# DLRM tower: the second tile's gram products set between the lookup products, two samples after each

**Profile.** The page is one execution under the profiler, slowest core; times in us unless marked ns, Lnnn a source line. Parts: engine busy times, 40 slices in busy tenths (PEclk is TensorE's granted clock), DMA queues, the critical chain, the costliest instruction groups (busy, mean ns, idle before and its releaser), DMA issues.

```text
span 389.8 us, 15565 instructions
## 1 busy us (share of the span) xinstructions
PE 340.1 (87%) x6320; PEld 316.6 (81%) x6320; DVE 293.1 (75%) x1157; ACT 148.9 (38%) x257; POOL 255.3 (65%) x263
## 2 busy tenths in 40 slices
PE   0387757899999999999999999999999999999857
PEld 0386646798899988898899989898889989999746
DVE  5499965999497959898597959796887959853241
ACT  2355035243414433343434342443334341444412
POOL 5777777778777787777777777767676777600000
PEclk9999997999999999999999999999999999999969
DMA  5957453232122421244113421243123312200000
GB/s 113 331 192 173 127 145 102 61 97 64 50 58 70 97 52 54 54 109 80 50 54 78 102 65 48 64 93 82 47 54 81 97 47 54 69 0 5 3 0 3
DMA packets 25401, 30.42 MB, mean 78 GB/s; under 512 B 7744, under 2 KB 19520, under 8 KB 25376
## 3 DMA queue, kind: packets, MB, share of 16 engines
q0 software_dynamic: 8192, 16.79, 16.0%
q1 hardware_dynamic: 14224, 11.10, 11.7%
q10 hardware_dynamic: 2960, 2.17, 2.2%
HBM read 30.03 MB, written 0.01 MB: 77 GB/s over the span
## 4 chain that ended last, share of the span: by engine, by line
PE 63%; DVE 21%; issue 6%; ACT 5%; DMA 3%; SPq 0%; ACTq 0%; DVEq 0%
PE tr_ps L361 26%; DVE onehot L523 16%; PE gram_ps L386 11%; PE tr_ps L372 6%; PE tower_ps L408 6%; PE tower_ps L409 4%; PE tower_ps L410 4%; DMA work<-in_lookup_tbl 3%; ACT vecs L597 3%; DVE table_lo L492 3%; PE tower_ps L464 2%; ACT work L600 1%; DVE pairs_lo L492 1%; PE tr_ps L408 1%; DVE work L538 1%
## 5 line engine op out<-in xcount | busy, mean ns | idle before, releaser
L335 POOL DMA_INDIRECT rows<-in_tbl,idx x256 | 254.5, 994 | 84.0 <-issue 75.3
L523 DVE TENSOR_SCALAR onehot<-ids_bc,row_no 128x256 fp32r<-128x256 int16 x640 | 197.6, 382 | 6.6 <-PE tr_ps L361 3.4
L361 PE MATMUL tr_ps<-onehot,table_hi 128*128 128x256 f32 x640 | 163.6, 294 | 24.7 <-DVE table_lo L492 18.7
L361 PE MATMUL tr_ps<-onehot,table_lo 128*128 128x256 f32 x640 | 157.1, 284 | 0.0
L361 PEld LDWEIGHTS tr_ps<-onehot,table_hi 128*128 128x128 f32 x640 | 123.1, 192 | 30.2 <-issue 20.1
L361 PEld LDWEIGHTS tr_ps<-onehot,table_lo 128*128 128x128 f32 x640 | 123.3, 193 | 0.0
L597 ACT ACTIVATE vecs<-tr_ps 128x512 f32<-128x512 f32 (+1 forms) x80 | 68.5, 879 | 82.1 <-PE tr_ps L361 71.7
L597 ACT ACTIVATE work<-gram_ps 128x208 f32<-128x208 f32 x64 | 34.9, 545 | 89.6 <-PE gram_ps L386 89.3
L538 DVE STREAM_TRANSPOSE work<-work 128x32 f32<-128x32 f32 x416 | 53.8, 195 | 12.5 <-ACT work L597 11.3
L386 PE MATMUL gram_ps<-vecs 128*26 128x26 f32 x4096 | 54.3, 191 | 5.6 <-issue 3.9
L386 PEld LDWEIGHTS gram_ps<-vecs 128*26 128x26 f32 x4096 | 44.6, 103 | 17.3 <-issue 5.0
(11 more groups left out here) (55 smaller groups left out, 250.0 us busy)
## 6 DMA issues: line engine op xcount, KB each, us to landing
work<-in_lookup_tbl SPq DMA_DIRECT2D x8, 512.0 KB, 5.3
rows<-in_tbl,idx POOLq DMA_INDIRECT x256
ids_bc<-in_lookup_ids SPq DMA_DIRECT2D x7, 384.0 KB
ids_bc<-in_lookup_ids SPq DMA_DIRECT2D x7, 256.0 KB
dense_next<-in_x_cols SPq DMA_DIRECT2D x8, 128.0 KB
raw_w<-in_lookup_tbl SPq DMA_DIRECT2D x2, 512.0 KB, 9.3
raw_w<-in_w_rows ACTq DMA_DIRECT2D x3, 256.0 KB, 5.0
ids_bc<-in_lookup_ids ACTq DMA_DIRECT2D x2, 256.0 KB
```

What stands on the lines that cost most here:

```text
L335: pool.indirect_dma_start(out=rows[s][:, f, :], out_offset=None, in_=tables[IN_SLOT[f]][:, :], in_offset=bass.IndirectOffsetOnAxis(ap=idx[ ...
L361: last = nc.tensor.matmul(tr_ps[n % 2][:, t, 0:NCOL], part[:, 2 * p + t, d * KD + k, :], onehot[:, step % RING, k, t, :], start=first_k an ...
L523: made = nc.vector.tensor_scalar(onehot[:, step % RING, k, t, :], ids_bc[:, 2 * p + t, :], row_no[:, d * KD + k:d * KD + k + 1], None, ALU ...
```

**Old kernel.**

| what | before |
|---|---|
| time, median of 3 executions | 392.11 us (391.74 to 392.73) |
| the profiled execution, its own time | 391.63 us |
| its span in the profile | 389.8 us |
| TensorE busy with products | 340.1 us (87%), 6320 products |
| VectorE busy | 293.1 us (75%) |
| ScalarE busy | 148.9 us (38%) |
| GpSimd busy | 255.3 us (65%) |
| lookup products, mean of one | 294 ns (high part), 284 ns (low part) |
| gram products, 4096, mean of one | 191 ns |
| granted TensorE clock, mean of the span | 0.982 |
| granted TensorE clock, 150.55 to 160.10 us | 1.00 |

**Task.**

```python
e = jnp.stack([tbl_0[ids[:, 0]], ..., tbl_25[ids[:, 25]]], axis=1)      # 2048 x 26 x 128
combined = jnp.concatenate([e, r_dense_x[:, None, :]], axis=1)
interact = jnp.einsum('bfd,bgd->bfg', combined, combined)
z = interact[:, _TRIU_I, _TRIU_J]
h = jnp.concatenate([z, r_dense_x], axis=1)
h = jnp.maximum(h @ W_top1 + b_top1, 0.0)
h = jnp.maximum(h @ W_top2 + b_top2, 0.0)
y = h @ W_top3
```

**Change tried.** In `AHEAD`, the half that was looked up and the gram group that followed it become one step: after each of the 16 lookup products, the gram products of two samples are issued. The other stages (the evacuation of a gram group, the signals) stay as they were, and the semaphores count as before. What is computed stays the same, and so do the first tile's groups and the last round.

```diff
         for r in range(GR):
-            AHEAD += look_up(r // 2, r % 2, 1) + grams_of(1, r)
+            AHEAD += of(0, "gram", [1], [r], [r // 2], [r % 2]) + look_up(r // 2, r % 2, 1)[1:]
...
-            def look_up(i, p, h, first=False):
+            def look_up(i, p, h, first=False, between=None):
...
-                    last.then_inc(onehot_used if d < DS - 1 else tr_ready, 1)
+                        done = k == KD - 1 and t == 1 and part is table_lo
+                        if done:
+                            last.then_inc(onehot_used if d < DS - 1 else tr_ready, 1)
+                        if between:
+                            between(d % 2 * 4 * KD + k * 4 + t * 2 + (part is table_lo))
...
-            def gram_products(i, s, r):
+            def gram_products(i, s, r, p=None, h=None):
...
-                for k, j in product(range(GRAM_Q), range(PER_MM)):
-                    sample = s * P + j * QS + r * GRAM_Q + k
-                    last = nc.tensor.matmul(out[j * SLOT:j * SLOT + FIELDS, k, :], vecs[:, sample, 0:FIELDS],
-                                            vecs[:, sample, 1:VECS], start=True, stop=True)
-                last.then_inc(gram_ready, 1)
+                places = list(product(range(GRAM_Q), range(PER_MM)))
+
+
+                def samples(first, last):
+                    for k, j in places[first:last]:
+                        sample = s * P + j * QS + r * GRAM_Q + k
+                        made = nc.tensor.matmul(out[j * SLOT:j * SLOT + FIELDS, k, :], vecs[:, sample, 0:FIELDS],
+                                                vecs[:, sample, 1:VECS], start=True, stop=True)
+                        if (k, j) == places[-1]:
+                            made.then_inc(gram_ready, 1)
+
+                if p is None:
+                    samples(0, len(places))
+                else:
+
+                    look_up(i + 1, p, h, between=lambda at: samples(2 * at, 2 * at + 2))
```

More of the change, by code:

```diff
@@ L635, in dense_vector, with evac_gram @@
                 copy(vecs[:, :, FIELDS], dense_next[:])
-            def evac_gram(i, s, r, first):
+            def evac_gram(i, s, r, *mixed, first):
                 n = s * GR + r
@@ L680, in take_round @@
                         if stage == "gram":
-                            evac_gram(i + chunk, *at, first)
+                            evac_gram(i + chunk, *at, first=first)
                         elif stage in stages:
```

**Predicted.** The prediction took TensorE as the bound: 5.1 us more in each of 28 groups, 143 us in all, gave 535 us; with some us perhaps given back by other engines' slack, it forecast 528 us, between 450 and 550.

**After the run.** Change in run time: +67.2%.

| what | before | after |
|---|---|---|
| time, median of 4 executions | 391.93 us | 655.54 us (652.6 to 657.94) |
| ratio to before | | 1.672 (95%: 1.664 to 1.680) |
| the profiled execution, its own time | 391.63 us | 656.82 us |
| its span | 389.8 us | 654.9 us |
| granted TensorE clock, mean of the span | 0.982 | 0.719 |

A forecast was written before the change was run, and what follows sets the result against it.

The forecast's parts named there:

- TensorE alone sets the time in these stretches, and there is no gap to fill.: Where the change acts, TensorE runs a gram group (0.86 us) and 16 lookup products (2.08 us) with nothing between.
- A trip costs about 0.34 us: Lookup to gram products and back: 1.23 us passed where 0.89 would do, so a round trip costs about 0.34 us.
- a lookup product with its four gram products takes 0.51 us: In the mixed groups: 0.21 + 3 x 0.012 + 0.26 = 0.51 us, so 8.1 us a group against 3.0 before.
- the 12 ns for a gram product: In the gram group, the starts of 64 products were taken to cover 0.76 us, 12 ns each.
- It is paid at every switch: In 28 groups, each round trip becomes 16, each paying about 0.34 us; the first gram load starts 0.21 us late.
- The sum of 535 us: Whole kernel: 5.1 us more in each of 28 groups, 143 us in all, giving 535 us.
- The slack of the other engines: In stretches that VectorE or GpSimd hold up, it may give back some us; likeliest case 528 us.
- The other side, gram products hidden under lookup products at 383 us.: Rival: 0.34 us belongs to a group's ends, gram products slip under lookup products; 383 us; faster by over 0.3%: chance 0.06.
- The other rival, a switch at the price of an exposed load of 0.1 us: Each switch costs only an exposed lookup load, 1.3 us more a group, 427 us; no chance of its own given.

**Why the prediction was wrong.**

The main cause of the outcome is the trip from lookup products to gram products and back, made 16 times a group instead of once. It costs twice: in time of its own, about 133 of the 264 us, and by the granted clock, which fell from 1.00 to 0.50 in the mixed stretches, about 121 us more. With the same products and a quarter of the trips the kernel took 426.3 us, against 655.5 us with all of them and 392 us before. With the trips kept and half of the gram products left out it still took 652.9 us.

- *TensorE alone sets the time in these stretches, and there is no gap to fill.* Right. 243.5 us of the 265.1 us that the span grew by lie in the seven stretches that hold lookup products and second-tile gram groups, from here on the mixed stretches. TensorE is busy throughout in them before and after, but for 1.2 to 1.5 us in the first.
- *A trip costs about 0.34 us, worked out from one trip of the kernel before, and a lookup product with its four gram products takes 0.51 us.* Right, a little too high. At a granted clock of 1.00 a lookup product with its four gram products took 0.48 us, and the 0.34 us fits. What was too high is the 12 ns for a gram product: the group that it was read from holds a pause of 0.19 us (between 153.81 and 154.00 us), and a neighbouring one spans 0.73 us and not 0.95 us, so its 63 steps take 0.55 us, 9 ns each:

```profile
156.42 0.73 PE L386 MATMUL gram_ps<-vecs 128*26 128x26 f32 x64
```

  A stretch would be 64 x 0.483 = 30.9 us; seven stretches would be 216 us against 83.2 us before, 133 us more, where the prediction had 143. Per trip added, a stretch grew by 0.26 us with 4 trips a group, 0.30 us with 8 and, by the 0.48 us, by 0.33 us with 16.
- *It is paid at every switch, where the first gram load starts late.* Right. In the changed kernel at the full clock that load started 0.31 us after the start of the lookup product ahead of it. When the gram products were made as wide as the lookup products, it started 0.08 us after it, though the types still changed from one to the other, so the wait belongs to the narrow products in their 32-partition slots; the width and the slots were not tried apart. The Trainium skill, TensorEngine Tiling (Array Packing), section Key Properties, states that a change of tiling mode, and not merely of the tile, drains TensorE; the trace agrees as far as it goes, with a first gram load 0.21 us behind the last lookup product's start in the kernel before, where the load for the next lookup product starts within 0.01 us of one.
- *The sum of 535 us took every duration at the full clock.* This is the step that failed: the prediction has no term for the clock, in its sum or among its rivals. The granted clock, 1.00 in these stretches before (0.88 in the first), fell to 0.50, 2.4 GHz to 1.2 GHz, in each of the seven, and a lookup product with its four gram products took 0.74 us in place of 0.48 us. The stretches took 326.7 us instead of 216: 110 us, and layer 2 behind them, begun at the lower clock, took another 10.8 us. The direct price is in one execution of a kernel with 8 trips a group, where the same instructions took 19.7 us at 1.00 and 29.6 us at 0.54. Without the fall of the clock the time would have been about 392 + 133 + 11 = 536 us, an estimate from these rows and not measured. That it lies on the prediction's 535 us is luck in part: 10 us too many for the trips and 11 us that are missing for the waits of the next point cancel.
- *The slack of the other engines may give back some us.* It did not: each interval between two mixed stretches became longer, by 1.6 to 3.5 us. Instead a wait that the prediction overlooked appeared: the gram step's wait for ScalarE now stands ahead of the lookup products and idles TensorE for 1.02 us a turn. Six of these are 6.1 us of the 11 us.
- *The other side, gram products hidden under lookup products at 383 us.* Nothing of it was seen; at none of the numbers of trips tried was a mixed stretch shorter than before. The other rival, a switch at the price of an exposed load of 0.1 us, is out too: at the full clock a trip added 0.26 to 0.33 us.

What brings the clock down was settled in part. With the first group of each stretch put back, which also removes the 1.02 us wait, and 16 trips in each other group, the clock was at 1.00 in the first 3 us of trips in one stretch of the loop and in the first 5.2 to 5.3 us in the other five, and then at 0.50 (572.1 us): the trips are enough by themselves. With 8 trips in each other group instead, the clock stayed at 1.00 in all six stretches of the loop (433.9 us), while with all four groups cut so it fell in five of six: there the beginning of the stretch did it, and the mix did not lift it again. Whether it is the 1.02 us wait alone or that wait together with the first trips was not separated. That a trip does too little work between its waits was not confirmed in the form tried: three lookup products a trip left six of seven stretches at 0.50 to 0.52. Nor are the short waits of the narrow products needed: with gram products of full width, where TensorE and its loads show no gap, the clock fell to 0.50 in all seven stretches, there with the 1.02 us wait left in. What in the alternation the clock answers to stays open.

**What to carry to other kernels.**

Before cutting a block of narrow, slot-placed products into another stream, read one boundary between the two in the trace, from the last product of one kind to the rhythm of the other, take off what the products themselves need, and multiply the rest by the new number of boundaries. Then ask whether the granted clock that those durations were read at will survive: here stretches in which the two kinds alternate after every product lost half of it, while TensorE's busy share of the span rose from 87% to 91%. A step that is merged with another also brings its waits to the front of the merged step.

**What the runs showed of the hardware that was not expected.**

- The granted clock can hold either level over a whole stretch of one and the same instruction stream. With 8 trips a group it was 1.00 throughout one stretch and 0.54 in the next; with three lookup products a trip 1.00 throughout one (46.05 us) and 0.52 in the one before (73.08 us). The Trainium skill, TensorE: Matmul & The Clock Gate, section What's actually happening, states that the recorded clock takes two levels only, 1.2 and 2.4 GHz; the traces agree, as every record of the granted clock in these runs is 0.5 or 1.0, and stretches between 0.50 and 1.00 are those in which it changed.
- At the lower clock a lookup product took 0.73 us with two gram products after it and 0.74 us with four, 0.01 us more.
- Gram products in a block start 9 ns apart on the mean in the kernel before (0.55 us for the 63 steps of the group at 156.42 us; most steps are 7 ns), with two recorded products for each sample. The Trainium skill, TensorE: Matmul & The Clock Gate, section "Wait — 56ns, not 53.3ns?", states that products never start closer than about 25 ns; here, with four slots taken in turn, they do, and the measurement decides.
